# A layer's normalisation split by PSUM bank, and two stripes of adjacency products put ahead of the next graph's transposes

### What is the reference?

```python
x = _layernorm(x + _L0_gnn_ref(x, adj, ...))   # gated, symmetrised adjacency: sigmoid(U U^T) * (W + W^T) / 2
x = _layernorm(x + _L1_gnn_ref(x, adj, ...))   # three GCN products with adj, hidden width 128
x = _layernorm(x + _L2_gnn_ref(x, adj, ...))   # adj @ (x @ weight) + bias
x = _layernorm(x + _L3_gnn_ref(x, adj, ...))   # (adj @ x + x) @ weight + bias, row norm, batch norm over graphs, relu
```

### What does the change do?

Layer 2's projection writes its pieces into the four banks of `acc` instead of `side`, one pair of banks for each half q of the projection; the new `norm_2` sums, squares, inverts and roots by q. It then finishes x for tiles 0 to 3 first and splits them into high and low parts (`L3_PIECES`), and tiles 4 to 15 after that. In `layers_3_and_0` the products of stripes 0 and 1 come before the first two units of the next graph. The 12 filler matmuls at the end of the loop body are taken out; 16 of them stand at the head of `layers_3_and_0` and `layer_3`, behind a wait for both sums of the norm.

```diff
@@ -255,6 +255,16 @@
             home = acc[:, KP + h, :] if e == 3 else turn[:, h, :]
             return home.rearrange("p (t c) -> p t c", c=C)
+        def by_q(ap, q):
+            return ap.rearrange("p (g q w) -> p g q w", g=KP, q=KP)[:, :, q, :]
+        def by_q_tiles(ap, q):
+            return ap.rearrange("p (g q t c) -> p g q t c", g=KP, q=KP, c=C)[:, :, q, :, :]
+        L3_PIECES = ((0, TQ), (TQ, T))
         x0 = y
         xs32 = xs[:, :, :].rearrange("p t c -> p (t c)").bitcast(F32)
@@ -469,7 +479,12 @@
                         for g in range(2):
                             rows_ = slice(g * C, (g + 1) * C)
                             a = q * W + t * P
-                            home = groups[:, g * KP + q, t, :] if e == 0 else natural(e, g)[:, q * TQ + t, :]
+                            if e == 0:
+                                home = groups[:, g * KP + q, t, :]
+                            elif e == 2:
+                                home = acc[:, q * KP + g, t * C:(t + 1) * C]
+                            else:
+                                home = natural(e, g)[:, q * TQ + t, :]
                             mm = nc.tensor.matmul(home, src[rows_, a:a + P], weights[rows_, :],
                                                   start=True, stop=True)
                     mm.then_inc(y_proj if e == 3 else proj, 1)
@@ -593,11 +608,14 @@
             def layer_3(b):
+                pe.wait_ge(e_sum, b * 2 * EPI + 5)
+                fill(acc[:, 0, :], 16)
                 pe.wait_ge(x_lo, b * 4 + 3 + OPEN)
                 for i in range(HALF):
+                    if i == TQ:
+                        pe.wait_ge(x_lo, b * 4 + 4 + OPEN)
                     for q in range(KP):
                         at_product(i, q)
-                pe.wait_ge(x_lo, b * 4 + 4 + OPEN)
                 for q in range(KP):
                     add_x(q)
                 for q in range(KP):
@@ -607,15 +625,14 @@
             def layers_3_and_0(b):
-                pe.wait_ge(e_sum, b * 2 * EPI - 1)
+                pe.wait_ge(e_sum, b * 2 * EPI)
+                fill(acc[:, 0, :], 16)
+                pe.wait_ge(x_lo, b * 4 - 1 + OPEN)
+                for i in range(2):
+                    for q in range(KP):
+                        at_product(i, q)
                 unit(b, 0, 0)
-                pe.wait_ge(x_lo, b * 4 - 1 + OPEN)
-                for q in range(KP):
-                    at_product(0, q)
-                pe.wait_ge(e_sum, b * 2 * EPI)
                 unit(b, 0, 1)
-                for q in range(KP):
-                    at_product(1, q)
                 for i in range(T):
                     n, s = b * T + i, i % 2
                     for q in range(Q):
@@ -712,7 +729,6 @@
                         pe.wait_ge(e_x, b * 2 * EPI + 2 + 2)
                     row_product(b, i)
                 project_halves(2, b, l2ws)
-                fill(acc[:, 0, :], 12)
             start_at_one(pe, *turned, proj)
             pe.sem_inc(l2_used, OPEN_L2)
@@ -830,11 +846,6 @@
                 act.wait_ge(e_inverse, b * 2 * EPI + 2 * e + h + 1)
                 nc.scalar.activation(rstd[:, 1, r], rstd[:, 0, r], ACT.Sqrt).then_inc(e_rstd, 1)
-            def root_both(b, e):
-
-                act.wait_ge(e_inverse, b * 2 * EPI + 2 * e + 2)
-                nc.scalar.activation(rstd[:, 1, :], rstd[:, 0, :], ACT.Sqrt).then_inc(e_rstd, 2)
-
             def x_high(b, e, h):
                 keep = C - 1 if e == 0 else C
@@ -940,12 +951,16 @@
                 norm_steps(b, 1, 1)
                 for c in range(KP):
                     evacuate(b, 2, c)
-                for h in range(2):
-                    squares(b, 2, h)
-                root_both(b, 2)
+                for q in range(KP):
+                    act.wait_ge(e_sum, b * 2 * EPI + 5 + q)
+                    nc.scalar.activation(by_q(sq, q), by_q(tmp, q), ACT.Square).then_inc(e_sq, 1)
+                for q in range(KP):
+                    act.wait_ge(e_inverse, b * 2 * EPI + 5 + q)
+                    nc.scalar.activation(by_q(rstd[:, 1, :], q), by_q(rstd[:, 0, :], q), ACT.Sqrt).then_inc(e_rstd, 1)
                 nc.scalar.activation(warm[:, :], ones[:, 0:1], ACT.Sigmoid)
-                for h in range(2):
-                    x_high(b, 2, h)
+                for n, r in enumerate(L3_PIECES):
+                    act.wait_ge(e_x, b * 2 * EPI + 5 + n)
+                    nc.scalar.activation(xs[:, r[0]:r[1], 0:C], piece_tiles(x, r), ACT.Copy).then_inc(x_hi, 1)
                 act.dma_start(x3_all[bass.ds(b, 1), :, :].rearrange("a p n -> p (a n)"), x[:, :]).then_inc(x3_out, 16)
             def layer_3(b):
@@ -1077,16 +1092,12 @@
                 def summed(h):
                     r = PIECES[e][h]
-                    if e < 2:
-                        dve.wait_ge(e_scaled, b * 4 + 2 * e + h + 1)
-                    else:
-                        dve.wait_ge(proj, (b + 1) * 2 * EPI + OPEN)
+                    dve.wait_ge(e_scaled, b * 4 + 2 * e + h + 1)
                     if e == 0:
                         dve.wait_ge(cent_x, b + 1)
                     elif h == 0:
                         dve.wait_ge(res_done, b * 2 + e)
-                    nc.vector.tensor_tensor(piece(tmp, r), piece(tmp, r) if e < 2 else turn[:, h, :],
-                                            piece((x0, x, xs32)[e], r), ALU.add).then_inc(e_sum, 1)
+                    nc.vector.tensor_tensor(piece(tmp, r), piece(tmp, r), piece((x0, x)[e], r), ALU.add).then_inc(e_sum, 1)
                 def sum_squares(h):
@@ -1133,18 +1144,6 @@
                     nc.vector.tensor_tensor(xs[:, s, C:C + keep], piece_tiles(x, r)[:, :, 0:keep], xs[:, s, 0:keep],
                                             ALU.subtract).then_inc(x_lo, 1)
-                if e == 2:
-                    for h in range(2):
-                        summed(h)
-                    for h in range(2):
-                        sum_squares(h)
-                    inverse((0, T), nth + 1, 2)
-                    deviation((0, T), nth + 1, 2)
-                    for h in range(2):
-                        normed(h, nth + 1)
-                    for h in range(2):
-                        low(h)
-                    return
                 first, second = PIECES[e]
                 scaled(0)
                 summed(0)
@@ -1166,6 +1165,64 @@
                 normed(1, nth + 1)
                 if e == 0:
                     low(1)
+            def norm_2(b):
+                nth = b * 2 * EPI + 5
+                def part_of(k, q):
+                    return by_q(rstd[:, k, :], q)
+                def summed(q):
+                    dve.wait_ge(proj, nth + q + OPEN)
+                    if q == 0:
+                        dve.wait_ge(res_done, b * 2 + 2)
+                    nc.vector.tensor_tensor(by_q(tmp, q), acc[:, q * KP:(q + 1) * KP, 0:TQ * C], by_q(xs32, q), ALU.add)\
+                      .then_inc(e_sum, 1)
+                def inverse(q):
+                    dve.wait_ge(e_sq, nth + q)
+                    nc.vector.tensor_reduce(part_of(0, q), by_q_tiles(sq, q), AX.X, ALU.add).then_inc(e_var, 1)
+                    dve.wait_ge(e_var, nth + q)
+                    nc.vector.tensor_scalar(part_of(0, q), part_of(0, q), 1.0 / C, LN_EPS, ALU.mult, ALU.add).then_inc(e_veps, 1)
+                    dve.wait_ge(e_veps, nth + q)
+                    nc.vector.reciprocal(part_of(0, q), part_of(0, q)).then_inc(e_inverse, 1)
+                def deviation(q):
+                    other = by_q(mean, q)
+                    dve.wait_ge(e_rstd, nth + q)
+                    nc.vector.reciprocal(other, part_of(1, q)).then_inc(e_newton, 1)
+                    step = 3 * (nth + q - 1)
+                    dve.wait_ge(e_newton, step + 1)
+                    nc.vector.tensor_tensor(other, other, part_of(0, q), ALU.mult).then_inc(e_newton, 1)
+                    dve.wait_ge(e_newton, step + 2)
+                    nc.vector.tensor_tensor(part_of(1, q), part_of(1, q), other, ALU.add).then_inc(e_newton, 1)
+                def normed(q, g):
+                    lo = (q + g * KP) * TQ
+                    r = (lo, lo + TQ)
+                    dve.wait_ge(e_newton, 3 * (nth + q))
+                    return nc.vector.scalar_tensor_tensor(piece_tiles(x, r), piece_tiles(tmp, r), 0.5,
+                                                          piece_spread(rstd[:, 1, :], r), ALU.mult, ALU.mult)
+                def low(n):
+                    s = slice(*L3_PIECES[n])
+                    dve.wait_ge(x_hi, b * 4 + 3 + n)
+                    nc.vector.tensor_tensor(xs[:, s, C:P], piece_tiles(x, L3_PIECES[n]), xs[:, s, 0:C], ALU.subtract)                      .then_inc(x_lo, 1)
+                summed(0)
+                summed(1)
+                inverse(0)
+                inverse(1)
+                deviation(0)
+                normed(0, 0).then_inc(e_x, 1)
+                deviation(1)
+                low(0)
```

(7 more changed lines are left out.)

### What did one profiled run look like?

How to read it: one execution, slowest core, us unless ns; L and a number is a source line. 1 busy time by engine, 2 the same in 40 slices (tenths; PEclk the granted TensorE clock), 3 DMA queues, 4 the chain that set the end, 5 groups by cost and what they waited for, 6 DMA issues and landing times.

```text
span 2395.3 us, 42402 instructions
## 1 busy us (share of the span) xinstructions
PE 2213.9 (92%) x13122; PEld 1037.9 (43%) x13122; DVE 1263.8 (53%) x2597; ACT 986.3 (41%) x2089; POOL 591.8 (25%) x588
## 2 busy tenths in 40 slices
PE   4889999998999989999899989999899998999986
PEld 2344444443445434454444534444344543445354
DVE  7951189323982159721795119832398115962147
ACT  5831078202761047510683117711376104741036
POOL 2420044201441024300342004420144102430014
PEclk9999999999999999999999999999999999999998
DMA  8930689017960389415891179802795038931531
GB/s 231 315 109 18 245 273 288 30 67 272 297 225 27 115 285 304 140 44 197 271 303 56 44 266 295 266 27 73 275 302 193 30 137 279 309 115 44 211 141 71
DMA packets 337741, 430.59 MB, mean 180 GB/s; under 512 B 17234, under 2 KB 280404, under 8 KB 323156
## 3 DMA queue, kind: packets, MB, share of 16 engines
q1 hardware_dynamic: 335056, 419.79, 52.9%
q10 hardware_dynamic: 2564, 8.92, 1.2%
HBM read 416.58 MB, written 12.06 MB: 179 GB/s over the span
## 4 chain that ended last, share of the span: by engine, by line
PE 75%; DVE 8%; DMA 7%; issue 5%; ACT 3%; POOL 1%; ACTq 0%; SPq 0%; POOLq 0%; DVEq 0%
PE acc L548 13%; PE side L440 10%; PE acc L503 9%; PE acc L504 9%; PE acc L505 9%; PE acc L451 8%; PE acc L566 6%; DMA col_ring<-adj 4%; PE side L443 3%; DMA ht<-adj 3%; PE side L493 2%; DVE at L1025 1%; PE side L473 1%; PE side L458 1%; ACT gate L801 1%
## 5 line engine op out<-in xcount | busy, mean ns | idle before, releaser
L1415 POOL TENSOR_TENSOR pair<-pair,gate 128x512 f32<-128x512 f32 x256 | 325.9, 1273 | 627.0 <-DVE pair L1024 599.1
L440 PE MATMUL side<-ident,col_ring 128*128 128x128 f32 x2048 | 341.0, 290 | 101.5 <-DVE at L1025 38.3
L548 PE MATMUL acc<-at,xs 128*64 128x512 f16 x3072 | 390.5, 394 | 27.2 <-DVE xs L1133 24.2
L440 PEld LDWEIGHTS side<-ident,col_ring 128*128 128x128 f32 x2048 | 219.5, 143 | 394.7 <-issue 216.8
L798 ACT ACTIVATE at<-side 128x512 f32 (+1 forms) x512 | 305.9, 597 | 202.4 <-PE side L440 173.4
L503 PE MATMUL acc<-at,pair 128*128 128x512 f16 (+1 forms) x1024 | 388.4, 379 | 0.0
L504 PE MATMUL acc<-at,pair 128*128 128x512 f16 (+1 forms) x1024 | 388.1, 379 | 0.0
L505 PE MATMUL acc<-at,pair 128*128 128x512 f16 (+1 forms) x1024 | 388.1, 379 | 0.0
L1025 DVE TENSOR_TENSOR at<-side,at 128x512 f32 (+1 forms) x512 | 350.0, 684 | 0.0
L801 ACT ACTIVATE gate<-side 128x512 f32<-128x512 f32 x512 | 305.0, 596 | 0.1
L451 PE MATMUL acc<-pair,v 128*64 128x512 f32 x1024 | 273.3, 618 | 6.0 <-POOL v L1428 6.0
(11 more groups left out here) (172 smaller groups left out, 2162.9 us busy)
## 6 DMA issues: line engine op xcount, KB each, us to landing
col_ring<-adj SPq DMA_DIRECT2D x512, 256.0 KB, 5.0
row_ring<-adj SPq DMA_DIRECT2D x128, 512.0 KB, 5.6
ht<-adj SPq DMA_DIRECT2D x128, 512.0 KB, 5.6
pair<-adj SPq DMA_DIRECT2D x40, 1024.0 KB, 7.3
row_ring<-adj SPq DMA_DIRECT2D x32, 1024.0 KB, 5.2
col_ring<-adj SPq DMA_DIRECT2D x24, 1024.0 KB, 6.7
ht<-adj SPq DMA_DIRECT2D x16, 1024.0 KB, 6.0
xs<-adj SPq DMA_DIRECT2D x16, 512.0 KB, 5.0
```

The costliest lines, as they stand in the source:

```text
L440: mm = nc.tensor.transpose(turn[:, q % 2, t * P:(t + 1) * P], col_ring[:, q, t, :], ident[:, :])
L548: mm = nc.tensor.matmul(acc[g * C:(g + 1) * C, home, :], xs[:, i, part_ * C:(part_ + 1) * C], at[:, h, i, c:c + W], start=(first and n == ...
L1415: nc.gpsimd.tensor_tensor(k, k, gate[:, 0, :], ALU.mult).then_inc(k_done[q], 1)
```

### How fast was the old version?

| what | value |
|---|---|
| median of 3 runs | 2397.58 us (2389.02 to 2400.06) |
| profiled execution | 2397.07 us, span 2395.3 us |
| PE busy | 2213.9 us, 92% |
| DVE, ACT, POOL busy | 1263.8, 986.3, 591.8 us |
| DMA, mean over the span | 180 GB/s |
| one unit's ScalarE copy (L798) | 597 ns |
| one unit's VectorE add (L1024), subtract (L1025) | 686, 684 ns |

### What was predicted before the run?

The norm's chain on VectorE and ScalarE sets layer 3's start; behind it layer 0 has DMA share 0.99, PE busy 78.47 of 80 us. Gains of 3, 2 and six times 0 sum to 5 us: 2392.5; predicted 2391 us, range 2379 to 2402.

### Faster or slower?

Change in run time: +0.86%.

| | us |
|---|---|
| before, median of 6 runs | 2394.95 (2389.02 to 2400.06) |
| changed, median of 6 runs | 2416.76 (2410.98 to 2419.92) |
| ratio changed / before | 1.0086, 95% interval 1.0066 to 1.0106 |
| span of the profiled execution, before and changed | 2395.3 and 2409.7 |

The kernel became slower by 0.86%.

The account below looks back on a forecast made before the run.

Parts of the forecast that it names:

- when the loop's return begins: At the six loop returns: the return, read as 3.75 us of issue, follows the projection at 577.7, the fill at about 581.5.
- 0 for each return: At each of six loop returns, between 1.2 us gained and 1 lost, counted as 0; third unit at 590.5 to 593.
- The rival for a slower end: Fill at the loop returns runs slow, delayed loads never caught up: 2 us at each of six, about 2405 us; slower 0.06.
- The gain behind the last graph: Last graph, layer 2 into 3: fill just ahead at full clock brings back 0.8 us and 2.4 us, about 3 us.
- Graph 0 into 1: End of graph 0's layer 2: a like PE wait of 3.40 us, which may give 2 us.
- The order of products and units: At the loop returns: first column buffer freed 2 to 4 us later, ahead of a stage full of DMA.
- The split of the norm: End of layer 2: first low part perhaps 0.8 us earlier than its end near 584.5.

### Why was the prediction wrong?

**The main cause.** TensorE's loop body returns to its head behind layer 2, and in the changed kernel it issues nothing of the next graph for 5.1 to 5.8 us there. The change took the filler matmuls out of that time and put 16 of them behind it, in front of the first products. With the norm's split kept and only the fill moved (order of before in both), the kernel took 2413.02 us with 16 fills at the head of the loop and 2387.26 us with 12 at its end; with the products first it was 2416.76 against 2392.41 us. So the fill at the head instead of the end costs some 25 us, more than the whole loss of 21.8 us. With the products first and no fill in the loop the kernel took 2399.49 us. Hence some 17 us of it are what the 16 fills at the head cost, and some 7 us what the 12 at the end had been worth.

**How it works.** In the changed kernel the fill began 7.1 to 7.8 us behind the start of layer 2's last projection at the six returns and ended at 12.3 to 13.9 us. The first low part of x was ready at 583.42 us at the return into graph 2 and its product started at 588.89 us, straight behind the fill. PE had been idle for 5.80 us, its granted clock was 0.50 from 580 to 584 us, the 1.2 GHz level, and 16 fills took 5.03 us there, up to 6.44 us at another return, against 3.63 us at the two places where no loop returns. Until they and the products behind them were done, no unit of layer 0 was issued: from 588 to 592 us VectorE, ScalarE and GpSimd had no work, and the DMA queues moved nothing.

**The step that failed: when the loop's return begins.** The prediction read the 3.75 us of issue between fill and first unit as the length of the return, and let it follow the projection once the fill was gone, with the new fill from 581.5 us. But the return ran while the fill was still busy, so what the trace of before showed was only the rest of it. Without the fill the whole of it showed, 5.80 us, and the fill began at 583.93 us. Doubling the fill at the loop's end from 12 to 24, with the split norm and the order of before, shows it: it left the first unit nearly where it was, 8.32 against 8.08 us behind the projection's start, and the visible gap fell from 3.4 to 1.0 us (means of six; at the best return to 0.17 us). Hence the fill's end, forecast for 585 to 588 us, came at 588.96 us, and the third unit, forecast for 590.5 to 593 us, at 594.50 us, in a timeline that runs 0.37 us later at this place. "0 for each return" was 3.0 us lost at each of six (mean), 18.0 us in all.

Counted from the start of the projection, the new fill was forecast for 5.7 us and began at 7.5 us (mean of six). Its length, 5.0 to 6.4 us, lay within the forecast's own terms: 16 at 0.23 us are 3.7 us, and twice that 7.4 us, by which the late end is 588.9 us and not the 588 us of the forecast. A smaller slip lay in the comparison: the third unit at 591.75 us was the latest of the six returns before, 15.99 us behind the projection, and their mean was 15.1 us. A third unit in the middle of the forecast would thus have been 0.9 us late already.

That the gap stands only where the loop returns is what the traces show, and of what happens in it they show a part. In the kernel before, the changed one and five variants with 0, 12 or 24 fills at the loop's end, each of the six returns has a packet of 16 KB in the DMA queue for instructions 4.4 to 6.5 us behind the projection's start, and PE's first instruction of the next graph comes 2.6 to 3.1 us behind the start of that packet. With 24 fills all six packets start while the fills still run. The Trainium skill, in "Runtime: NRT & Kernel Launch", section "Instruction fetch mechanics", says that a taken branch to a target outside the present window has to fetch it by DMA before execution goes on. The packets agree with that; that PE waits for them is inferred from their times, and the profile doesn't say which engine the queue serves. The Trainium skill's page "TensorE: Matmul & The Clock Gate" gives TensorE a queue of 64 entries in the table at its head. A sequencer that goes on to the branch while its fills stand in a queue fits the run with 24 fills; the depth was not tried.

**The rival for a slower end** was a slow fill with loads that are never caught up, 2 us at each return and about 2405 us. It had the right mechanism (a slow fill, and lost time that is not won back) with too small a size, 2 us at each return instead of 3.0 us, since it rested on the same start of the fill.

**The gain behind the last graph** was forecast as 3 us and measured as 4.0 us from the last projection to the end: the first 96 products took 10.55 us instead of 12.95 us and started 1.5 us sooner (7.35 instead of 8.84 us behind the projection). The granted clock was 1.00 from the fill on, where before it was 0.56 over the first 5.57 us of the products. This step was right.

**Graph 0 into 1** was to give 2 us. The third unit did start 1.35 us sooner behind the projection (12.96 against 14.31 us), but by the next projection the graph had taken 0.6 us more, not less, in the one trace of each kernel: what was won had been lost again by then, and where is not shown.

**The order of products and units** was suspected to free the column buffers 2 to 4 us too late. In the changed kernel the first unit's transposes began 7.0 us later behind the projection than before at the return into graph 2 (15.47 against 8.44 us). About half of that is the order's: with the old order and the fill left at the head they began at 12.45 us, with the new order and the fill at the loop's end at 12.03 us. The delay was thus forecast well, but the loss does not follow it. These two kernels have nearly the same first unit and took 2413.02 and 2392.41 us. Their third units differ, 18.0 and 14.9 us behind the projection (means of six), and the time per graph with them, 286.15 and 283.10 us. Over all seven kernels traced the two go together, from 281.20 us per graph with the third unit at 13.6 us to 286.31 us with it at 18.9 us. Putting the order back alone, with the fill left at the head, won 3.7 us by the medians (2413.02 us); the intervals of the ratios to before (1.0042 to 1.0082 against 1.0066 to 1.0106) overlap, so a small cost of the order is not shown.

**The split of the norm** was taken as a small gain, with the first low part some 0.8 us earlier. The products of layer 3 started 1.4 us earlier from graph 0 into 1 (7.35 instead of 8.75 us behind the projection) and 1.5 us earlier in the last graph, so this term was too small. With the order and the loop's fill as before, and four fills more ahead of the last graph's layer 3, it took the kernel from 2396.26 to 2387.26 us, ratio 0.9967 (0.9953 to 0.9981).

### What carries over to other kernels?

An idle gap that is read behind some work may have begun under that work; before the work is moved, ask what the gap would be without it. Filler matmuls that keep the clock up belong where TensorE can't do anything else, here under the return of the loop: with 24 of them at its end and the split norm the kernel took 0.63% less than before, with 16 behind the return in front of the first products, and the rest of this change, 0.86% more. A filler that stands in front of work with its data ready is paid in full, and more at the low clock: up to 6.44 us for 16 here, against 3.63 us.

### What did the runs show of the hardware that was not expected?

In the changed kernel the return of TensorE's loop left PE idle for 5.1 to 5.8 us, with nothing queued ahead of it; 0.80 us of such a wait stands also where no loop returns, from graph 0 into 1. With 24 matmuls of 128 x 512 queued ahead the idle time was 0.17 to 2.01 us, and PE began the next graph 8.32 us behind the projection's start, hardly later than the 8.08 us with 12 ahead (means of six).

The granted clock fell to 0.50 around the return at all six returns of the changed kernel, at four of six with the split norm, the old order and 12 fills at the loop's end, and at one of six with 24. The length of the gap doesn't settle it: at three returns of the kernel before the clock was still high for the first unit. Into graph 6 its transposes took 0.63 us behind a gap of 3.63 us, and into graph 3 they took 1.09 us behind a gap of the same 3.63 us.
